# Masking the transposed scores after the exponential, on GpSimd, in place of mask products on TensorE

**Profiler page.** One profiled execution on the slowest core, in us unless ns is written; L12 is line 12 of the kernel. 1 busy time (PEld: TensorE's weight loads), 2 busy tenths in 40 slices (PEclk: granted clock), 3 DMA queues, 4 the chain that ended last, 5 costly groups with the idle time before them and its releaser, 6 DMA issues.

```text
span 127.5 us, 2119 instructions; the slowest of 8 cores (125.8 to 127.5 us)
## 1 busy us (share of the span) xinstructions
PE 107.5 (84%) x705; PEld 76.4 (60%) x708; DVE 95.8 (75%) x215; ACT 69.9 (55%) x137; POOL 41.8 (33%) x74
## 2 busy tenths in 40 slices
PE   5758978897976889969999999997994999999910
PEld 2128877886964435647655676644551688889800
DVE  5648799967986999999989589995498243737462
ACT  4143678738669996837853388859770122214100
POOL 7731689898595029940000000000003600000020
PEclk9999999999999999999999999999999999999998
DMA  4999999999999999993000000000000000000002
GB/s 125 228 300 294 307 256 219 303 355 347 324 301 316 308 339 379 324 360 135 0 5 0 0 0 5 0 3 0 5 0 0 5 8 0 0 0 0 0 0 82
DMA packets 3788, 17.95 MB, mean 141 GB/s; under 512 B 688, under 2 KB 1344, under 8 KB 2880
## 3 DMA queue, kind: packets, MB, share of 16 engines
q0 software_dynamic: 720, 11.01, 25.9%
q1 hardware_dynamic: 3056, 6.79, 19.4%
HBM read 17.53 MB, written 0.26 MB: 140 GB/s over the span
## 4 chain that ended last, share of the span: by engine, by line
PE 53%; DVE 25%; DMA 8%; issue 6%; ACT 4%; SPq 2%; DVEq 0%; POOL 0%; ACTq 0%
PE bank L958 29%; PE score L958 17%; DMA x_sb<-x 8%; DVE score L796 6%; DVE stats L722 3%; PE score L974 3%; SPq L474 2%; PE bank L1057 2%; DVE xn L753 2%; DVE wq_lo L762 2%; PE bank L974 2%; DVE m_hl L802 2%; DVE looked_dve L813 2%; DVE xT_lo L780 2%; DVE k_st L776 1%
## 5 line engine op out<-in xcount | busy, mean ns | idle before, releaser
L525 POOL TENSOR_TENSOR rstd<-var_eps,expo 128x1 f32<-128x1 f32 x12 | 8.0, 663 | 68.8 <-DVE var_eps L730 68.8
L796 DVE CUSTOM_DVE_ANT_0 score<-score,mask_sb 128x512 f32<-128x512 f32 (+3 forms) x32 | 25.8, 844 | 2.9 <-PE score L958 2.7
L665 ACT ACTIVATE prob<-bank 128x512 f32<-128x512 f32 (+2 forms) x40 | 20.1, 553 | 7.6 <-PE bank L958 7.1
L958 PE MATMUL score<-kT,qT 128*128 128x512 f32 (+1 forms) x48 | 15.6, 406 | 1.4 <-issue 1.1
L958 PE MATMUL bank<-no_data 128*128 128x512 bf16 x42 | 13.8, 447 | 3.0 <-issue 1.6
L958 PE MATMUL bank<-qT,kT 128*128 128x512 f32 (+3 forms) x64 | 14.8, 324 | 0.3 <-ACT qT L657 0.3
L958 PEld LDWEIGHTS bank<-qT,kT 128*128 128x128 f32 x64 | 10.3, 189 | 4.5 <-ACT prob L665 2.3
L974 PE MATMUL bank<-ident_sb,xn 128*128 128x128 f32 x36 | 6.8, 320 | 5.3 <-DVE xn L753 4.4
L958 PEld LDWEIGHTS score<-kT,qT 128*128 128x128 f32 x48 | 7.3, 188 | 4.7 <-issue 3.9
L678 ACT ACTIVATE looked<-w_gu_first 128x1024 bf16<-128x1024 f32 x9 | 9.5, 1058 | 0.2
L974 PEld LDWEIGHTS bank<-ident_sb,xn 128*128 128x128 f32 x36 | 4.6, 161 | 8.2 <-DVE xn L753 6.4
(11 more groups left out here) (140 smaller groups left out, 244.4 us busy)
## 6 DMA issues: line engine op xcount, KB each, us to landing
w_gu_first<-ffn_gu POOLq DMA_DIRECT2D x3, 2048.0 KB, 13.7
w_down<-ffn_down POOLq DMA_DIRECT2D x1, 3584.0 KB, 21.3
x_sb<-x SPq DMA_DIRECT2D x8, 256.0 KB, 9.7
wq_raw<-w_q SPq DMA_DIRECT2D x1, 1024.0 KB, 8.7
wo_raw<-wo SPq DMA_DIRECT2D x1, 1024.0 KB, 15.0
w_gu_last<-ffn_gu POOLq DMA_DIRECT2D x1, 1024.0 KB, 11.7
gate_sc<-gate_scale SPq DMA_DIRECT2D x1, 896.0 KB, 11.4
wkv_raw<-w_kv SPq DMA_DIRECT2D x1, 512.0 KB, 4.7
```

The lines of the kernel that those rows point to most:

```text
L525: nc.gpsimd.tensor_tensor(rstd[:, slot:slot + 1], var_eps[:, slot:slot + 1], expo[:], ALU.pow).then_inc(rstd_ready, 1)
L665: nc.scalar.activation(prob[:, g % CG, PROB_AT[b]:PROB_AT[b + 1]], bank[SHIFTED[turn % 3]][:, ST_FIRST[b]:ST_FIRST[b] + ST_WIDTH[b]], ACT. ...
L796: op = nc.vector.tensor_tensor_reduce(sc, sc, mask_sb[:, S - width:S], 1.0, -3 * BIG, ALU.add, ALU.max, rowmax[:, g, qb:qb + 1])
L958: return nc.tensor.matmul(o, l, r, start=start, stop=stop)
```

**Old kernel.**

| | before |
|---|---|
| time, median of 3 runs | 129.39 us (129.17 to 129.55) |
| span of the profiled execution, slowest core | 127.5 us |
| span of all cores | 125.8 to 127.5 us |
| PE busy | 107.5 us (84%) |
| DVE busy | 95.8 us (75%) |
| ACT busy | 69.9 us (55%) |
| POOL busy | 41.8 us (33%) |
| chain that ended last | PE 53%, DVE 25%, DMA 8% |
| first turned maxima on PE | 48.9 us |
| last product of values ends | 88.2 us |

**Task.**

```python
q = (layernorm(x) @ Wq.T); k = (layernorm(x) @ Wk.T); v = (layernorm(x) @ Wv.T)   # 32, 8, 8 heads of 16
q, k = rope(q), rope(k)                                  # each key head serves 4 query heads
logits = einsum('bhqd,bhkd->bhqk', q, k) / sqrt(16)
logits = where(causal, logits, finfo.min)                # causal: key <= query
attn = softmax(logits)
x = x + layernorm(einsum('bhqk,bhkd->bhqd', attn, v) @ Wo.T)
h = silu(layernorm(x) @ gate.T) * (layernorm(x) @ up.T)  # gate, up, down: integers times a scale
x = x + layernorm(h @ down.T)
```

**Modification.** The mask products go. After ScalarE's exponential, GpSimd multiplies the bits of the 64 columns of each key tile, taken as 32-bit integers, by 0 or 1 ("MASK"): one operation for a bank of one or two tiles, in place, 40 in all. The products of values wait for it. The maxima's split goes from VectorE to GpSimd (16 small operations). wo is split in eight halves, one a group, in place of four whole pieces ahead of the groups.

```diff
-    pool += [("LATE",), ("GU", 3), ("DOWN",)] + [("WO_SPLIT", h) for h in range(GQ)]
+    pool += [("GU", 3), ("DOWN",)]
     def shifted(g, *banks):
         if 0 <= g < NKV:
             pe.extend(("ST", g, b) for b in banks)
-            pe.append(("LATE", g, banks))
             act.extend(("ST", g, b) for b in banks)
+            pool.extend(("MASK", g, b) for b in banks)
...
-    dve.append(("MP", 0))
+    pool.append(("MP", 0))
     score(1, 3)
-    dve.append(("MP", 1))
+    pool.append(("MP", 1))
...
             if g + 1 < NKV:
-                dve.append(("MP", g + 1))
+                pool.append(("MP", g + 1))
+        pool.append(("WO_SPLIT", g))
         shifted(g, 0, 1)
...
-        late_sb = sb("late_sb", [16, P + QW], BF16)
+        late_sb = sb("late_sb", [P, QW], I32)
...
+        def own_keys(g, b):
+
+            at = sorted(PROB_AT[b] + valid - ST_FIRST[b] for *_, valid in ST_BANKS[b])
+            step = at[-1] - at[0] if len(at) > 1 else QW
+            columns = prob[:, g % CG, at[0]:at[0] + step * len(at)] if at[0] + step * len(at) <= PROB_AT[SB] else None
+            if columns is None:
+                raise ValueError("the columns of a bank run over the end of a group's")
+            return columns.rearrange("p (n c) -> p n c", c=step)[:, :, 0:QW]
...
-                elif kind == "LATE":
-                    pool.wait_ge(masks_loaded, 48)
-                    nc.gpsimd.tensor_copy(late_sb[:], late_raw[:]).then_inc(late_ready, 1)
+                elif kind == "MASK":
+
+                    _, g, b = item
+                    if MASK_AT[item] == 0:
+                        pool.wait_ge(masks_loaded, 48)
+                    pool.wait_ge(shifted_read, SHIFTED_AT["ST", g, b] + 1)
+                    own = own_keys(g, b).bitcast(I32)
+                    late = late_sb[:].unsqueeze(1).broadcast_to([P, len(ST_BANKS[b]), QW])
+                    nc.gpsimd.tensor_tensor(own, own, late, ALU.mult).then_inc(masked, 1)
...
+                elif kind == "MP":
+
+                    g = item[1]
+                    pool.wait_ge(max_ready, max(S_AT["S", g, part] for part in SCORE_PARTS) + 1)
+                    nc.gpsimd.tensor_copy(m_hl[:, g, :, 0], rowmax[:, g]).then_inc(mhi_ready, 1)
+                    pool.wait_ge(mhi_ready, MP_AT[item] + 1)
+                    nc.gpsimd.tensor_tensor(m_hl[:, g, :, 1], rowmax[:, g], m_hl[:, g, :, 0].bitcast(F32), ALU.subtract).then_inc(mlo_ready, 1)
...
-                    h = item[1]
-                    if h == 0:
+                    k = item[1]
+                    h, cols = k // 2, slice(HID // 2 * (k % 2), HID // 2 * (k % 2 + 1))
+                    if k == 0:
                         pool.wait_ge(wo_loaded, 16)
-                    nc.gpsimd.tensor_copy(wo_hi[:, h], wo_raw[:, h]).then_inc(wo_hi_ready, 1)
-                    pool.wait_ge(wo_hi_ready, h + 1)
-                    nc.gpsimd.tensor_tensor(wo_lo[:, h], wo_raw[:, h], wo_hi[:, h].bitcast(F32), ALU.subtract).then_inc(wo_lo_ready, 1)
+                    nc.gpsimd.tensor_copy(wo_hi[:, h, cols], wo_raw[:, h, cols]).then_inc(wo_hi_ready, 1)
+                    pool.wait_ge(wo_hi_ready, k + 1)
+                    nc.gpsimd.tensor_tensor(wo_lo[:, h, cols], wo_raw[:, h, cols], wo_hi[:, h, cols].bitcast(F32), ALU.subtract).then_inc(wo_lo_ready, 1)
...
-                elif kind == "LATE":
-
-                    _, g, banks = item
-                    pe.wait_ge(late_ready, 1)
-                    for b in banks:
-                        o = bank[SHIFTED[SHIFTED_AT["ST", g, b] % 3]]
-                        for n, (_, _, _, valid) in enumerate(ST_BANKS[b]):
-                            op = mm(o[:, valid:valid + QW], late_sb[:, 0:P], late_sb[:, P:P + QW], False, n == len(ST_BANKS[b]) - 1)
-                        op.then_inc(shifted_done, 1)
...
-                    pe.wait_ge(shifted_read, SHIFTED_AT["ST", CG * u + CG - 1, b] + 1)
+                    pe.wait_ge(masked, MASK_AT["MASK", CG * u + CG - 1, b] + 1)
...
-    late_key = np.concatenate([late, np.tile(np.eye(16), (1, GQ))], axis=1).astype(np.float32)
+    late = np.where(np.arange(P)[:, None] > CORES * np.arange(16)[None] + core, 0.0, 1.0)
+    late_key = np.tile(late, (1, GQ)).astype(np.int32)
```

More of the change, by code:

```diff
@@ L235 @@
 N_S = len(S_AT)
-MP_AT = {it: k for k, it in enumerate(it for it in DVE_STEPS if it[0] == "MP")}
+MP_AT = {it: k for k, it in enumerate(it for it in POOL_STEPS if it[0] == "MP")}
+MASK_AT = {it: k for k, it in enumerate(it for it in POOL_STEPS if it[0] == "MASK")}
 FFN = [("GU", 0), ("GU", 1), ("T", 0), ("GU", 2), ("D", 0), ("T", 1), ("GU", 3), ("T", 2), ("D", 1), ("T", 3), ("D", 2), ("D", 3)]
@@ L307, in decoder_layer @@
             xT_lo = sb("xT_lo", [P, 2, HT, P], F32R, st)
-            late_raw = sb("late_raw", [16, P + QW], F32, st)
             q_raw = sb("q_raw", [P, HID], F32, st)
@@ L374, in decoder_layer @@
         s_done, max_ready, mhi_ready, mlo_ready = sem("s_done"), sem("max_ready"), sem("mhi_ready"), sem("mlo_ready")
-        late_ready, shifted_done, shifted_read, pv_done = sem("late_ready"), sem("shifted_done"), sem("shifted_read"), sem("pv_done")
+        shifted_done, shifted_read, masked, pv_done = sem("shifted_done"), sem("shifted_read"), sem("masked"), sem("pv_done")
         o_ready, ot_done, inv_ready, atn_ready = sem("o_ready"), sem("ot_done"), sem("inv_ready"), sem("atn_ready")
@@ L487, in _ @@
             load(mask_sb[:, S - 2 * P:S], mask_s, masks_loaded)
-            load(late_raw[:], late_key, masks_loaded)
+            load(late_sb[:], late_key, masks_loaded)
             load(up_sc[:], up_scale, scales_loaded)
@@ L797, in _ @@
                     op.then_inc(max_ready, 1)
[L798 to L804, removed]
                 elif kind == "LOOK":
@@ L1062, in _ @@
                         for n, (j, first, col, _) in enumerate(ST_BANKS[b]):
-                            op = mm(o[:, col:col + QW * (HB - first)], kT[:, g // 2, P * j:P * (j + 1)], qT[:, g, QW * first:HB * QW], n == 0, False)
-                    if kind == "M":
-                        op.then_inc(shifted_done, 1)
-                elif kind == "LATE":
-                    _, g, banks = item
-                    pe.wait_ge(late_ready, 1)
-                    for b in banks:
-                        o = bank[SHIFTED[SHIFTED_AT["ST", g, b] % 3]]
-                        for n, (_, _, _, valid) in enumerate(ST_BANKS[b]):
-                            op = mm(o[:, valid:valid + QW], late_sb[:, 0:P], late_sb[:, P:P + QW], False, n == len(ST_BANKS[b]) - 1)
-                        op.then_inc(shifted_done, 1)
+                            op = mm(o[:, col:col + QW * (HB - first)], kT[:, g // 2, P * j:P * (j + 1)], qT[:, g, QW * first:HB * QW], n == 0, n == len(ST_BANKS[b]) - 1)
+                    op.then_inc(shifted_done, 1)
                 elif kind == "PV":
                     _, u, b = item
-                    pe.wait_ge(shifted_read, SHIFTED_AT["ST", CG * u + CG - 1, b] + 1)
+                    pe.wait_ge(masked, MASK_AT["MASK", CG * u + CG - 1, b] + 1)
                     if b == 0:
@@ L1096, in _ @@
                     pe.wait_ge(ahi_ready, 1)
-                    pe.wait_ge(wo_lo_ready, GQ)
+                    pe.wait_ge(wo_lo_ready, 2 * GQ)
                     product_of_high(bank[3], lambda h: at_hi[:, h], lambda h: wo_hi[:, h], lambda h: wo_lo[:, h], range(GQ))
@@ L1192, in _constants @@
     mask_s = np.where(np.arange(2 * P)[None] > CORES * i.reshape(P, 1) + core, -BIG, 0.0).astype(np.float32)
-    late = np.where(np.arange(P)[None] > CORES * np.arange(16)[:, None] + core, -BIG, 0.0)
-    late_key = np.concatenate([late, np.tile(np.eye(16), (1, GQ))], axis=1).astype(np.float32)
+    late = np.where(np.arange(P)[:, None] > CORES * np.arange(16)[None] + core, 0.0, 1.0)
+    late_key = np.tile(late, (1, GQ)).astype(np.int32)
     inv_freq = (np.float32(1.0) / np.float32(10000.0) ** (np.arange(0, HD, 2, dtype=np.float32) / np.float32(HD))).astype(np.float32)
```

**Effect.** Run time went up by 10.9%.

The changed kernel takes 143.44 us (142.91 to 144.46, 4 runs), the kernel before 129.47 us (4 runs): a ratio of 1.109, 95% interval 1.100 to 1.117. It is 14 us slower. In the profiled execution the cores' spans are 137.7 to 141.7 us, their mean granted clocks 0.865 to 0.930; before, they were 125.8 to 127.5 us and 0.962 to 0.995.

A forecast was written before the change was run, and what follows sets the result against it. TensorE, busy almost without a break from 49 to 88 us, led the waits, VectorE's maxima close behind; GpSimd would become nearly as tight. Sum: 129.4 - 2.5 (groups) + 4.5 (tail) = 131.4 us, between 126.3 and 134.5.

The forecast's parts named there:

- the term for the tail: From the last maxima to the last products of values: most of seven VectorE looks each hold up one GpSimd operation, about 4.5 us lost.
- The relief of TensorE: Groups up to the last: 64 mask products leave TensorE; 2.5 us of the possible 5 won, GpSimd becoming nearly as tight.
- The five masks: GpSimd's masks in each group: 2 x 0.34 + 3 x 0.53 = 2.3 us.
- The half split of wo: GpSimd's part of wo in each group: half of 0.61 + 1.26, 0.9 us.
- The 0.9 us at the start: First split of the maxima on VectorE, which waited on a GpSimd subtraction (1.20 us, not about 0.17): some 0.9 us comes back.
- the way by which the prediction saw the kernel end faster: Looks do not hold GpSimd up as a rule, TensorE's whole relief arrives: 129.4 - 3.4 = 126.0 us; faster by over 0.3%: chance 0.33.

**Why the prediction was wrong.**

The forecast was 131.4 us, at most 134.5; the measured time is 143.4. The direction was right, the size not: the term for the tail was too small, and a second cause had no term at all. The first alone was enough to miss: with the second taken away the changed kernel took 137.4 us, still over 134.5.

- **The main cause, 7.8 of the 14.0 us: VectorE's looks and GpSimd's work hold each other up.** A look is a pass of VectorE that multiplies 1,024 columns of weights by themselves. The prediction read this from one subtraction of GpSimd that took 2.37 us in place of 1.26 beside a look, and put 4.5 us on the last groups. The mechanism was right. With the seven looks at the down weights left out, the time fell from 143.4 to 135.9 us; with the looks made by a maximum over one operand, VectorE as busy as ever, to 135.7. That makes the term 7.8 us. The step that failed is the size of this term: the sum let most of the seven looks hold one operation each, and nothing more. In the trace all seven held one, so that the nine operations of GpSimd from the last maxima to the last mask of the group before took 10.0 us in place of 3.4; the looks stretched as well (1.38 us on average in place of 1.22). TensorE waited twice, 2.4 us for the last maxima and 4.7 us for a mask, and its clock fell to 0.56 there, for which the sum had no term: from the first product of values behind the second wait to the last it took 6.3 us, and 4.8 in the kernel with both losses taken away, at full clock. The end of the values came 8.0 us later than before. The Trainium skill, "SBUF — State Buffer", section "Who interferes with whom", says that a VectorE instruction with two SBUF inputs contends with a GpSimd instruction that reads SBUF, that the port pair which the two share is an exclusive lock, and that a VectorE instruction with at most one SBUF input, outside the modes that use both port pairs, does not contend. The traces agree in both directions: GpSimd's copy of the last maxima (four columns) took 1.16 us beside a two-input look and 0.19 beside a one-input one, and in the kernel before VectorE's subtraction on four columns took 1.20 us beside a GpSimd subtraction of 1.26.

- **The step that had no term, 6.1 us: TensorE's code got 128 instructions shorter.** The prediction treated the 64 mask products as work alone. They are also code ahead of the branch into the feed-forward part. The pause of TensorE at that branch grew from 1.4 us to between 4.2 and 4.8, and behind it the granted clock fell from 1.00 to 0.57 and the feed-forward stage, 27.0 us long before, took 27.8 to 30.3 (the longest of these on four cores that also ran at 0.81 later on, for a reason that stays open). With 64 narrow products that compute nothing added far ahead, so that the code is as long as before, the changed kernel took 6.05 us less, with the pause at 1.4 and the stage at 27.0 again. With the same products added to the kernel before, the pause appeared there: 4.3 to 5.0 us, and 134.8 in place of 129.6 us. The two lengths with the long pause lie 256 instructions apart, and the two with the short one are equal. The Trainium skill, "Runtime: NRT & Kernel Launch", section "Instruction fetch mechanics", says that an engine's code is fetched ahead in blocks of 256 instructions, and that a taken branch to outside the fetched window waits for a fetch. The pauses agree with such a period: about equally long at two lengths 256 instructions apart, and short halfway between. That a fetch is what TensorE waits for was not seen itself, since the trace names no cause for the pause; that the length of the code ahead of the branch decides it is shown.

- **The relief of TensorE was smaller still than forecast, for the reason given.** The prediction counted 2.5 us of a possible 5 as won, as GpSimd becomes nearly as tight as TensorE was. Measured against the first score, the turned maxima of group 6 came 1.7 us earlier, and with both losses taken away the last product of values 1.2 us earlier. In the groups without products of values GpSimd leads the chain and sets the pace (the chain of the changed kernel's slowest core):

```profile
55.03 1.82 POOL prob L570 x5
56.85 0.14 POOL m_hl L591
...
57.07 0.20 POOL m_hl L593
57.27 0.34 POOL wo_hi L609
...
57.68 0.74 POOL wo_lo L611
58.42 1.82 POOL prob L570 x5
```

That is 3.4 us from one group to the next, where it was 3.9 before; the prediction had put it at 3.7 to 3.9. The five masks, 1.9 us, were put at 2.3, from means of float operations (0.53 and 0.34 us) in which some longer ones are mixed: most of those took 0.46 and 0.32, and so do the masks. The half split of wo, put at 0.9, took 1.1. Of the 1.8 us won by group 3 only 0.5 was left at group 4, ahead of which the products of the first values wait for a mask, and by group 6 it was 1.7 again.

- **The 0.9 us at the start did not come.** The prediction read it on the slowest core, where the first split of the maxima took 1.20 us beside GpSimd's subtraction. There it was ready 7.9 us after the first score product, and in the changed kernel, no longer held up, after 7.0 on every core. But ScalarE, which copies the turned maxima, first has to finish four looks of its own (43.6 to 48.3 us on the slowest core of the changed kernel). It began that copy after 8.2 us on all eight cores of the changed kernel and on six of the kernel before; on the other two it had been 8.7 and 8.8. So 0.5 us came back, on two cores.

With both losses taken away the change is worth a ratio of 0.992. So the way by which the prediction saw the kernel end faster, 126.0 us with the whole relief arriving, was not open either: GpSimd's pace and the waits for masks leave about 1 us of it. The 3.4 us in that alternative was also not worked out: the prediction's own count of the relief was 4 us of mask products and 0.9 at the start.

**What to carry to other kernels.**

Before work moves to GpSimd, list what VectorE runs at that time by its number of SBUF operands. A two-operand pass that was free filler becomes a brake on the critical path (here 7.8 us), and a one-operand form of it may cost nothing, as the maximum here. When instructions are removed ahead of a branch, look at the pause behind it before the time is put down to the change: padding with idle products, in the changed kernel and in the old one, tells the two apart in two runs. And a term read from one collision should be multiplied by every pass that finds an operation queued beside it (here seven of seven, 0.85 to 1.0 us each), with what waits for the last of them.

**What the runs showed of the hardware.**

- The length of TensorE's code ahead of a taken branch, changed by 128 instructions, changed the pause at it from 1.4 to 4.2 us and more. In a kernel otherwise untouched the whole cost was 5.2 us of 129.6.
- Some 3.3 of these 5.2 us are the pause. The rest is mostly the clock behind it: after 1.4 us of pause it stayed at 1.00, and after 4.2 us and more it fell to its lower level once work resumed (0.50 to 0.64 in the first 2.3 us), and in the kernel that only had the longer code it was back at means of 0.97 to 1.00 over the cores in the 23 us from 106 us on. In the changed kernel the means from 112 to 136 us were 0.83 to 0.99: four of its cores stood at 0.81 for 17 us and more, a value between the two levels that no other profile here shows.
- A wait of TensorE earlier on (clock near 0.56 for 11 us in the last groups) left no trace in the feed-forward stage where the pause was short: it ran at 1.00 all the same. Whether the two together bring the stretch at 0.81 was not tested.
- Integer multiplication of 128 columns in place took GpSimd 0.46 us, and 0.32 us for 64 columns, as long as the float operations of the same sizes (0.46 us for the sum of 128 columns and 0.32 for a product of 64, when nothing else holds them).
- VectorE's passes with both operands in SBUF and GpSimd's operations held each other up, one operation a pass: seven passes of together 8.1 us and seven operations of together 2.8 us became 9.3 and 9.4 us. Beside a VectorE maximum over one operand, and beside a subtraction with one operand in PSUM, GpSimd's operations kept their usual length. One operand alone is no warrant: beside VectorE's subtraction of each row's mean from x (one operand of 128x512), a GpSimd product of 64 columns took 0.50 to 0.61 us in the kernel before, in place of 0.32.
